# VectorE's order in a recommender kernel: the third pair's brand product ahead of the weights of features

**Profile.** How to read it: one execution, slowest core, us unless ns; L and a number is a source line. 1 busy time by engine, 2 the same in 40 slices (tenths; PEclk the granted TensorE clock), 3 DMA queues, 4 the chain that set the end, 5 groups by cost and what they waited for, 6 DMA issues and landing times.

```text
span 57.8 us, 1199 instructions
## 1 busy us (share of the span) xinstructions
PE 46.6 (81%) x420; PEld 34.3 (59%) x422; DVE 34.0 (59%) x121; ACT 24.0 (41%) x70; POOL 31.9 (55%) x39
## 2 busy tenths in 40 slices
PE   1999999989999601999899699699699796969420
PEld 0343477877784501898479489499486674748120
DVE  1129989999379993039905007956019959576610
ACT  0554168839725105200623642650842634535310
POOL 4077777777777767777776777776774000000000
PEclk9999999999999996555599999999999999999995
DMA  0698222222223122323222222232113100000000
GB/s 0 100 301 281 12 12 13 11 24 15 15 15 12 13 11 18 15 13 15 12 24 12 13 12 16 12 21 13 13 22 16 8 0 0 0 0 0 0 6 6
DMA packets 2183, 1.60 MB, mean 28 GB/s; under 512 B 1025, under 2 KB 1921, under 8 KB 2177
## 3 DMA queue, kind: packets, MB, share of 16 engines
q0 software_dynamic: 1024, 0.54, 17.5%
q1 hardware_dynamic: 720, 0.49, 3.3%
q10 hardware_dynamic: 432, 0.49, 2.7%
HBM read 1.51 MB, written 0.01 MB: 26 GB/s over the span
## 4 chain that ended last, share of the span: by engine, by line
PE 72%; DVE 11%; ACT 8%; issue 4%
PE psH L745 16%; PE psX L782 13%; PE psF L714 9%; PE psH L755 8%; PE psH L768 6%; ACT h L363 6%; PE psH L757 6%; PE psF L719 4%; PE psH L695 4%; PE psH L776 3%; PE psId L695 2%; DVE hot L548 1%; DVE dup L530 1%; DVE terms L435 1%; DVE same L522 1%
## 5 line engine op out<-in xcount | busy, mean ns | idle before, releaser
L314 POOL DMA_INDIRECT Z<-user_rec,ridx x16 | 15.7, 980 | 6.4 <-issue 4.3
L314 POOL DMA_INDIRECT Z<-item_rec,ridx x16 | 15.5, 970 | 4.9 <-issue 4.9
L745 PE MATMUL psH<-XT,w_sb 101*128 101x256 f32 (+1 forms) x36 | 10.1, 408 | 2.8 <-ACT XT L354 2.8
L572 DVE TENSOR_SCALAR h<-psH,facts_sb 128x256 f32<-128x256 f32 (+1 forms) x8 | 3.6, 450 | 12.9 <-PE psH L745 12.9
L363 ACT ACTIVATE h<-psH,facts_sb 128x256 f32<-128x256 f32 (+1 forms) x9 | 4.1, 450 | 12.0 <-PE psH L757 12.0
L745 PEld LDWEIGHTS psH<-XT,w_sb 101*128 101x128 f32 x36 | 6.3, 205 | 3.7 <-issue 3.2
L782 PE MATMUL psX<-still 128*128 128x512 bf16 x23 | 7.2, 480 | 1.3 <-DVE still L421 1.2
L714 PE MATMUL psF<-part,hot 125*128 125x100 bf16 x96 | 7.4, 213 | 0.0
L768 PE MATMUL psH<-h,w_sb 128*64 128x128 f32 x32 | 4.1, 307 | 3.9 <-ACT h L363 3.9
L358 ACT ACTIVATE h<-psH,facts_sb 128x256 f32<-128x256 f32 (+1 forms) x10 | 4.5, 453 | 5.1 <-PE psH L745 5.0
L755 PE MATMUL psH<-h,w_sb 128*128 128x256 f32 (+1 forms) x18 | 6.2, 427 | 0.4
(11 more groups left out here) (85 smaller groups left out, 66.4 us busy)
## 6 DMA issues: line engine op xcount, KB each, us to landing
w_sb<-weights ACTq DMA_DIRECT2D x1, 288.0 KB, 4.2
emap<-spread SPq DMA_DIRECT2D x1, 256.0 KB, 3.9
Z<-user_rec,ridx POOLq DMA_INDIRECT x16, 3.2
Z<-item_rec,ridx POOLq DMA_INDIRECT x16, 2.9
tab<-tables ACTq DMA_DIRECT2D x1, 153.0 KB, 3.1
slot_sb<-slots SPq DMA_DIRECT2D x1, 128.5 KB, 2.9
ids<-ints SPq DMA_DIRECT2D x1, 72.0 KB, 3.9
facts_sb<-facts ACTq DMA_DIRECT2D x1, 35.0 KB, 2.1
```

The source lines that it names most:

```text
L314: pool.indirect_dma_start(out=Z[:, t, at:at + REC], out_offset=None, in_=table, in_offset=bass.IndirectOffsetOnAxis(ap=ridx[:, f, t:t + 1] ...
L745: nc.tensor.matmul(psH1[c][:, 0:SIZES[g] * P], w1s[:, c * P:(c + 1) * P], XT[:, tokens(g)], start=True, stop=True).then_inc(h1_done, 1)
```

**Old kernel.**

- time, median of 3 runs: 60.19 us (59.82 to 60.8)
- the profiled execution: its time: 59.76 us
- its span in the profile: 57.8 us
- TensorE matmul busy: 46.6 us (81%)
- VectorE busy: 34.0 us (59%)
- ScalarE busy: 24.0 us (41%)
- GpSimd busy: 31.9 us (55%)
- mean granted TensorE clock: 0.928
- share of the chain that ended last: TensorE, VectorE, ScalarE: 72%, 11%, 8%

**Reference program.**

```python
feat = feat.at[rows, off + idx[:, 0]].set(1.0)      # for each of 9 features
feat = feat.at[:, NUM_FEATURES - 1].set(price[:, 0] / 1000.0)
logit_dense = feat @ w_dense + b_dense
square_of_sum = jnp.square(feat @ fm_v)
sum_of_square = jnp.square(feat) @ jnp.square(fm_v)
logit_fm = 0.5 * jnp.sum(square_of_sum - sum_of_square, axis=1)
deep_in = jnp.concatenate(embs + [price], axis=1)
h = jax.nn.relu(deep_in @ W1 + b1)                  # 101 -> 256
h = jax.nn.relu(h @ W2 + b2)                        # -> 128
h = jax.nn.relu(h @ W3 + b3)                        # -> 64
return logit_dense + logit_fm + (h @ Wo + bo)[:, 0]
```

**Modification.** VectorE's program takes `brand_block(2)` directly after its last one-hot matrix, ahead of `weights_of_features` and `price_terms`. `weights_of_rows` moves into the loop, behind `h1b(1)` and `brand_block(3)`. The first machine batch, groups 0 and 1, comes after group 2 of the loop instead of group 1, for `MACHINE_AFTER` is changed. No instruction is added or left out, and the other engines' programs are the same.

```diff
-MACHINE_AFTER = {1: (0, 1), 3: (2, 3), 5: (4, 5), 6: (6,), 7: (7,), 8: (8,)}
+MACHINE_AFTER = {2: (0, 1), 3: (2, 3), 5: (4, 5), 6: (6,), 7: (7,), 8: (8,)}
...
             one_hot(12)
             one_hot(14)
+            brand_block(2)
             _, compared = weights_of_features()
             price_terms()
-            m = weights_of_rows(compared)
-            dve.wait_ge(dve_done, m)
-            for g in range(GROUPS):
+            for g in range(1, GROUPS):
                 if g >= SHARED:
                     h1b(g)
                 if g + 2 < GROUPS:
                     brand_block(g + 2)
+                if g == 1:
+                    m = weights_of_rows(compared)
+                    dve.wait_ge(dve_done, m)
                 if g == GROUPS - 2:
                     dve.wait_ge(flag_ready, 1)
```

**Predicted.** The prediction took TensorE as the bound engine: 2.77 us of gap and up to 2.9 us of clock, together some 5.6 us, capped by gathers at 3.4 plus perhaps a few tenths; 60.2 less 3.5 gives 56.7 us, range 55.4 to 58.4.

**Effect.** Run time went down by 7.2%.

The changed kernel takes 55.81 us (median of 4 runs) against 60.03 us before (4 runs); the ratio is 0.928 (95% interval 0.916 to 0.940). Timed again in another round it takes 55.73 us against 59.93 us, ratio 0.926 (0.917 to 0.934). The gain is 4.2 us.

What follows compares the result with a forecast made beforehand.

Steps and rivals of the forecast that it cites:

- TensorE's gap of 2.77 us closes: Ahead of the second pair's layer 1: with the brand product near 17 us, ScalarE goes on at 19.04 us, ending TensorE's 2.77 us idle.
- The granted clock no longer falls behind the gap, worth up to 2.9 us: In the six microseconds behind TensorE's gap: full clock instead of 0.50 would save up to 2.9 us of 5.77 us busy.
- The gathers cap the gain at 3.4 us from the seventh pair on: At the seventh pair's transposition: its rows land at about 40.9 us, so it comes only 3.4 us earlier than 44.29.
- From there the tail is as before, which may give a few tenths more: After the seventh pair's transposition: tail unchanged, but a transposition waiting for rows finds other inputs ready, perhaps a few tenths more.
- The moved weights fall into VectorE's idle time: On VectorE: the weights moved later fit into its idle time; the change adds and removes no work.
- The strongest way to no gain, that the new waits for rows cost the clock again: At the last groups: waits for gathered rows halve TensorE's clock, time stays near 60.3 us; chance of within 2% 0.08.

**Why the prediction was right, and where its sum was short.**

The main cause is the early product: the third pair's brand product now comes ahead of the weights. Before, VectorE worked 4.9 us (16.84 to 21.74) on weights and price terms that nobody needed yet, ScalarE's next copy and TensorE's layer 1 of the second pair stood behind it, and TensorE idled for 2.77 us and then ran at half its clock. By layer 1 of the third pair the change wins 5.5 us (24.17 instead of 29.68), some 3 from the gap and 2.5 from the clock; the gathers then let 3.9 us of them through to the final sum. With the product moved alone, and all else as before, two executions took 55.95 and 56.41 us, against 59.93 us before and 55.73 us for the whole change. With only the weights of rows and the first machine batch postponed the kernel took 58.42 us, and its trace shows that even this comes from the same place: the product came 3.7 us behind the first of the weights instead of 4.9, and the gap was 1.59 us.

Point by point:

- *TensorE's gap of 2.77 us closes.* It did: layer 1 of the second pair starts at 19.94 instead of 22.93 us, without idle time ahead of it; "about 20.16" had been forecast.
- *The granted clock no longer falls behind the gap, worth up to 2.9 us.* It stays at 1.00, and it is worth 2.5 us: layer 1 of the third pair follows that of the second after 4.23 us (19.94 to 24.17) instead of 6.75 (22.93 to 29.68). Filling the old gap with 12 matmuls on zeros, with VectorE's order left alone, gave the same 4.23 us and a time of 57.92 us, so the clock's part is shown by itself. The 2.9 was half of TensorE's busy time. Between those two layers that busy time fell by 2.7 us (6.52 to 3.79), while TensorE's idle time there, a wait for ScalarE's relu, grew by 0.2 (0.23 to 0.44). The Trainium skill ("TensorE: Matmul & The Clock Gate", Part 1) says that the clock has two levels and that how busy the engine has been decides between them; these two traces agree, with 0.50 behind the idle 2.77 us and 1.00 behind the same stretch filled.
- *The gathers cap the gain at 3.4 us from the seventh pair on.* This held almost exactly: the seventh pair's transposition, which was not to start before about 40.9 us, started at 40.89 us after a wait of 1.25 us. That it is right to a hundredth is luck: the gather was issued 0.27 us earlier than in before, and the transposition started 0.24 us after the rows had landed, and the forecast had neither. TensorE was 5.5 us ahead at layer 1 of the fourth pair (28.29 against 33.79 us), 4.36 ahead at the sixth pair's transposition, 3.40 at the seventh's. With four of the first gathers left out both waits vanished, the seventh pair's transposition started at 38.81 us, and the kernel took 54.43 us.
- *From there the tail is as before, which may give a few tenths more.* This is the term that was too small; the sum allowed 0.1 us for it. From the seventh pair's transposition to the final sum it takes 10.79 us (40.89 to 51.68) instead of 11.25 (44.29 to 55.54). While TensorE waits for the rows, ScalarE finishes the relu that layer 3 otherwise waits 0.44 us for. So 3.40 and 0.46 us, and 0.14 us behind the final sum, make the 4.0 us by which the span is shorter; 3.5 were forecast. The forecast also started from 60.19 us, while the later medians of before are 59.93 and 60.03. The 0.5 us of span and these 0.2 to 0.3 account for most of the 0.9 to 1.0 us between the forecast 56.7 and the measured 55.7 to 55.8, which lies inside the range; the rest is not explained.
- *The moved weights fall into VectorE's idle time.* They did, with little to spare: with the whole change VectorE's relu for the second pair still waits 0.16 us for TensorE. The forecast did not separate the parts, though: with the weights of rows left ahead of that relu, TensorE waited 0.41 us for it, and layer 3 of the second pair came 0.67 us later behind that of the first. Postponing them avoids this, but in the kernel as it is the gathers hide the difference.
- *The strongest way to no gain, that the new waits for rows cost the clock again.* They did not: the waits of 0.99 and 1.25 us stand in a stretch with a clock of 1.00 (29 to 45 us).

**What to carry to other kernels.**

When an engine that is half idle holds up the bound one, look for what it does first that nobody needs yet; moving that back cost nothing here and won 5.5 us for a wait of 2.77, since the clock behind the wait had been 0.50. Then ask which steady stream, here one gather each 1.25 us, the faster engine will run into, and cap the gain there: 5.5 us won early were 3.9 us at the final sum. A part of a change that shows no effect while another bound holds the end is not thereby worthless; lift the bound before judging it.

**What the runs showed of the hardware.**

In the kernel before, the clock fell to 0.50 at about 22.2 us, inside the idle stretch of 2.77 us that ended at 22.93, and was 1.00 again from 29.0 us. With a stretch of 1.59 us (only the weights of rows and the first machine batch postponed) it was 1.00 through the stretch and fell 0.75 us after its end, to near 0.50 from 23.0 to 26.4 us. With the stretch of the kernel before filled by matmuls it stayed at 1.00. In the changed kernel it did not fall in a stretch with waits of 0.99 and 1.25 us. But a long idle stretch is not the only thing that a fall was seen behind: with four gathers left out it fell at about 48.8 us, near the end, though TensorE had had no wait longer than 0.55 us since 14 us, and in the first profile of the changed kernel it was 0.50 from 13 to 23 us, with TensorE busy in all ten microseconds; why is open. So these traces give no rule of how long is too long.

One gather of 128 records takes GpSimd 0.94 to 1.15 us, most often 0.94 or 0.95, and the next starts 0.30 us later. The time from its issue to its landing is 2.9 us in the median of the item records, and over all gathers of the six profiles that the rows come from it varies from 2.7 to 4.3 us.
